# Moving the y copy behind the v bank's wait, and the GELU table load behind the last y copy

## What was changed

`y_out(b, c - 1)` copies the y of the group before to `y_hi`. It stood ahead of the sigmoid of the decay; now it stands behind the wait for the bank of v, ahead of the copy of v. VectorE's program is not changed: it does `y_lo` of group c - 1 ahead of the decay work of group c. The load of the GELU table stood between the first and the second transposed chunk of an FFN; now it follows the last `y_out` of a row, ahead of the third chunk.

```diff
             def ffn(f, begun):
 
                 t1_out(f, 0)
-                load_table(ACT.Gelu)
                 t1_out(f, 1)
                 begun()
                 t1_out(f, 2)
@@
                                ACT.Copy).then_inc(s_mse, 1)
-                if c >= 1:
-                    y_out(b, c - 1)
                 src = bank(JOB_A)
                 act.activation(decay[:], src, ACT.Sigmoid, bias=two[:]).then_inc(s_ina, 1)
                 src = bank(JOB_V)
+                if c >= 1:
+                    act.wait_ge(s_y, KC * b + c)
+                    y_out(b, c - 1)
                 act.activation(vt[:], src, ACT.Copy).then_inc(s_ina, 1)
@@
                 def begun():
                     y_out(b, KC - 1)
+                    load_table(ACT.Gelu)
```

## The program it belongs to

```python
# x: (4, 512, 512) f32; one gated-memory attention between two half FFNs
x = x + 0.5 * ffn(layernorm(x))      # top-2 of 8 experts per batch row, 16 heads
x = x + attn(layernorm(x))
x = x + 0.5 * ffn(layernorm(x))
# attn:
proj = x @ w_in.T                    # q, k, v, a, g
q = q * rsqrt(mean(q * q) + eps)     # per head
k = tanh(k); a = clip(sigmoid(a + 2.0), 0.6, 0.9995); u = k * v
prefix = cumprod(a)                  # per chunk of 64 tokens
acc = cumsum(u / maximum(prefix, 1e-6))
mem = prefix * (state + acc)         # scan over chunks
y = gate * (q * mem) + (1 - gate) * v            # gate = sigmoid(g)
out = y @ w_out.T
# ffn: softmax router over the whole row, gelu(x @ w1 + b1) @ w2 + b2 per head, + x, @ w3 + b3
```

## The kernel as it stood

| what | value |
|---|---|
| time, median of 3 runs | 568.76 us (568.16 to 569.97) |
| time of the profiled execution | 568.16 us |
| span of its trace | 566.4 us |
| busy: TensorE, VectorE, ScalarE, GpSimd | 504.7, 405.5, 231.6, 137.1 us |
| TensorE busy, 265 to 333 us (a projection stage, third row) | 67.30 of 68 us |
| TensorE busy, 333 to 372 us (the end of that row) | 37.26 of 39 us |
| TensorE busy, 372 to 440 us (the last attention) | 67.98 of 68 us |
| TensorE busy, 440 to 566 us (the second FFN) | 106.85 of 126 us |

### Its profile

The page is one execution under the profiler, slowest core; times in us unless marked ns, Lnnn a source line. Parts: engine busy times, 40 slices in busy tenths (PEclk is TensorE's granted clock), DMA queues, the critical chain, the costliest instruction groups (busy, mean ns, idle before and its releaser), DMA issues.

```text
span 566.4 us, 9049 instructions
## 1 busy us (share of the span) xinstructions
PE 504.7 (89%) x3372; PEld 359.9 (64%) x3372; DVE 405.5 (72%) x778; ACT 231.6 (41%) x390; POOL 137.1 (24%) x145
## 2 busy tenths in 40 slices
PE   0546899999999999999999999999999647999997
PEld 0533676566686666768666676866667634677776
DVE  4869886996864786686578568658877468988752
ACT  0145554324725223471433336243343238656540
POOL 5140013364001224401222430133331102221220
PEclk9886999999999999999999999999999888899999
DMA  8995004000002000010200000035535520013112
GB/s 339 409 368 242 1 0 169 0 1 1 37 20 92 3 0 2 1 38 20 93 0 0 0 0 37 19 130 196 193 142 185 217 75 2 20 59 110 49 46 93
DMA packets 15796, 48.21 MB, mean 85 GB/s; under 512 B 1168, under 2 KB 1168, under 8 KB 14224
## 3 DMA queue, kind: packets, MB, share of 16 engines
q1 hardware_dynamic: 15760, 47.73, 22.4%
HBM read 39.34 MB, written 8.39 MB: 84 GB/s over the span
## 4 chain that ended last, share of the span: by engine, by line
PE 73%; DVE 11%; issue 6%; SPq 3%; POOL 3%; DMA 3%; ACT 1%; DVEq 0%; POOLq 0%
PE bank L727 11%; PE bank L728 10%; PE bank L732 10%; PE bank L408 10%; PE bank L410 9%; PE bank L409 9%; DMA route_w<-in_switch_w 3%; SPq L434 2%; POOL rs L1131 2%; DVE h_lo L1341 2%; PE bank L562 2%; PE bank L531 2%; PE bank L638 1%; DVE h_hi L1340 1%; PE bank L674 1%
## 5 line engine op out<-in xcount | busy, mean ns | idle before, releaser
L727 PE MATMUL bank<-xh,win_hi 128*128 128x512 f32 x300 | 133.7, 446 | 0.0
L728 PE MATMUL bank<-xl,win_hi 128*128 128x512 f32 x300 | 118.1, 394 | 0.0
L732 PE MATMUL bank<-xbf,win_lo 128*128 128x512 bf16 x312 | 85.2, 382 | 0.0
L1131 POOL TENSOR_TENSOR rs<-ms,neg_half 128x16 f32<-128x16 f32 x16 | 49.9, 3116 | 143.9 <-ACT ms L951 143.9
L727 PEld LDWEIGHTS bank<-xh,win_hi 128*128 128x128 f32 x300 | 56.4, 188 | 21.0 <-issue 3.2
L728 PEld LDWEIGHTS bank<-xl,win_hi 128*128 128x128 f32 x300 | 56.5, 188 | 11.1
L1118 POOL TENSOR_TENSOR xa<-xa,tables 128x512 f32<-128x512 f32 x28 | 38.6, 1392 | 69.2 <-DVE z_lo L1359 36.5
L408 PE MATMUL bank<-w_hi,z_hi 128*128 128x512 f32 x128 | 51.7, 404 | 0.0
L410 PE MATMUL bank<-w_hi,z_lo 128*128 128x512 f32 x128 | 50.1, 391 | 0.0
L409 PE MATMUL bank<-w_lo,z_hi 128*128 128x512 f32 x128 | 50.0, 391 | 0.0
L732 PEld LDWEIGHTS bank<-xbf,win_lo 128*128 128x128 bf16 x312 | 25.5, 98 | 35.5 <-issue 21.3
(11 more groups left out here) (199 smaller groups left out, 1000.8 us busy)
## 6 DMA issues: line engine op xcount, KB each, us to landing
raw<-in_w_in SPq DMA_DIRECT2D x4, 1280.0 KB, 10.3
route_w<-in_switch_w SPq DMA_DIRECT2D x4, 1280.0 KB, 5.4
route_w<-in_switch_w SPq DMA_DIRECT2D x9, 512.0 KB, 15.4
xa<-in_x SPq DMA_DIRECT2D x4, 1024.0 KB, 5.3
route_w<-in_switch_w SPq DMA_DIRECT2D x2, 2048.0 KB, 15.6
out<-x SPq DMA_DIRECT2D x16, 256.0 KB, 2.0
x_dram<-x1p SPq DMA_DIRECT2D x12, 256.0 KB, 2.0
xa<-x_dram SPq DMA_DIRECT2D x3, 1024.0 KB, 6.1
```

The lines of the kernel that those rows point to most:

```text
L727: pe.matmul(bank[:], win_hi[:, c, r, k, :], xh[:, k, :], start=(k == 0), stop=False)
L728: pe.matmul(bank[:], win_hi[:, c, r, k, :], xl[:, k, :], start=False, stop=False)
L732: mm = pe.matmul(bank[:], win_lo[:, c, r, k, :], xbf[:, k, :], start=False, stop=(k == KC - 1))
L1131: pool.tensor_tensor(rs[:], ms[:], neg_half[:], ALU.pow).then_inc(s_rs, 1)
```

## On the chip

Slower: a run takes 1.0% more time than it did.

The changed kernel takes 574.43 us (median of 6 runs, 573.85 to 575.01) against 568.56 us before (median of 6 runs, 567.09 to 569.97). That is 5.87 us more, a ratio of 1.0102 with a 95% interval of 1.0086 to 1.0119. The profiled execution took 573.66 us, and its span is 571.9 us against 566.4 us. The forecast was 570.9 us, in a range of 569.0 to 572.3 us: the side was right and the size was not.

What follows compares the result with a forecast made beforehand. The prediction took TensorE to bound the kernel where the change acts. It summed losses of 1.4 + 0.3 + 0.7 = 2.4 us, some perhaps absorbed, and forecast 570.9 us, range 569.0 to 572.3.

Steps and rivals of the forecast that it cites:

- TensorE bounds the kernel and only slack could be used up: Projection stages: TensorE is busy 67.98 of 68 us, so moving ScalarE's work there can gain almost nothing.
- the late chain is nearly absorbed in the middle rows: Middle rows: VectorE's decay chain starts 3.1 us later; about 2.5 us of idling before the q product nearly absorbs it.
- a stretched scan: Two groups of each row: decay scan meets GpSimd's bias additions, 2.00 us instead of 1.23, y 0.8 us later.
- looked only at GELU: Row ends: late y makes GELU up to 0.5 us later, three times; half counted, 0.7 us.
- the table load by itself costs nothing: Third transposed chunk moves from 338.93 to about 339.3; the following GELU had 0.8 us of idle time.
- The last attention: LayerNorm statistics fill the gap after late y_lo; q product 2.5 us later; 1.4 and 0.3 us counted.
- The stall: Last attention: last y_lo ends at about 437.9, TensorE wants it at 436.54; new stall of about 1.4 us.
- The wait ahead of the sums of q squared: Last attention: later statistics hold ScalarE's normalising before the last group by 0.4 us, 0.3 counted.
- The term for the middle rows: Stretched decay scans delay y and GELU in three rows; half of the delay counted, 0.7 us.

## Review

### Why the prediction was right in its direction and wrong in its size

**The main cause.** The change delays ScalarE's copy of y by about 3 us, and VectorE, which works in order, has to form the remainder of y from it before it starts the decay chain of the next group. In the middle rows the late chain runs into GpSimd's bias additions, which costs 3.33 us at the three row ends; in the last attention the LayerNorm statistics stand between it and the q product, which costs 2.19 us. Nothing on ScalarE got slower. With VectorE's remainder put behind the first decay scan, and ScalarE's program exactly as changed, the kernel took 569.45 us beside 568.58 of before; with the change as it stands it took 574.43 us. In the trace with the remainder moved both losses were gone. The 0.9 us that were left lie in other stretches.

**That TensorE bounds the kernel and only slack could be used up.** This held. No stage got faster in a way that could be put down to the change.

**That the late chain is nearly absorbed in the middle rows.** This was the step that failed. It was reasoned that the 2.5 us for which VectorE idled ahead of the q product take up the 3.1 us. They do when nothing else changes. But the chain moved from a time in which GpSimd computed the reciprocal root into the one in which it adds a bias to the residual. The clip of the decay went from 0.42 to 1.49 us and an operation on 8 columns from 0.18 to 1.15 us, so y came 2.2 us later, where the prediction had counted on 0.8 from a stretched scan. It is worked out so: its last operation moved from 336.42 to 340.27 us, less the 1.63 us by which the row end began later. With GpSimd's additions cut to 8 columns behind the same late copy, y came only 0.2 us later, worked out in the same way (337.00 us, less 0.41), so the absorption itself was judged rightly and the collision was not.

The prediction had foreseen a collision, but named the decay scan as its victim, on one stretched scan of the first row, and counted 0.7 us for three rows. In five of the six groups the scan kept its 1.22 to 1.23 us: in the last group of the third row the additions had ended 0.07 us before it started. Only in the third group of the first row did it take 2.27 us, where it had taken 2.00 before. The victims were the two short operations ahead of it, and the price was 3.33 us where 0.7 were counted, the part of the table load behind the late y included.

The rows of before could have told this. The clip at 325.74 us, moved by 3.1 us, starts at 328.84 us, already inside the additions that begin at 328.64 us. And the operation on 8 columns had been stretched twice before the change, to 0.90 and 0.89 us, in the second group of the second and the third row, while GpSimd spread its factors (1.23 and 1.24 us instead of 1.04). With the additions cut from 512 to 8 columns the change cost the row ends nothing (88.41 us for the three, 88.40 before) and the kernel took 571.62 us; the same cut in the kernel before made no difference (568.83 against 568.88 us).

**How the late y reaches TensorE at a row's end.** The prediction looked only at GELU. The first path is another: VectorE's next remainder, that of the first transposed chunk, stands behind the last y operation, and TensorE waited 0.94 us for it ahead of the first expert matmuls. With the y copy moved alone and the table load at its old place the row ends still lost 2.72 of 3.33 us, and the kernel took 573.59 us.

**That the table load by itself costs nothing.** This held: moved alone, it gave 569.19 us beside 568.58, with the interval of the ratio from 0.9990 to 1.0014. But the two parts of the change aren't independent. Behind a late y the load ends late, and TensorE waits 0.4 to 0.6 us per row end for GELU's output. The trace of the kernel with the y copy alone shows 0.61 us less over three row ends.

**The last attention.** The mechanism was right: a late remainder of y, then the LayerNorm statistics, then a late q product and a stall of TensorE ahead of the last group's y. The stall was forecast at 1.4 us and measured at 1.45. The wait ahead of the sums of q squared was forecast at 0.3 and measured at 0.38. Both the remainder and TensorE's need for it came about 0.5 us later than forecast, since the wait at the sums of q squared delays the whole last group, so the stall kept its size. The whole stage lost 2.19 us where 1.7 were counted. By the starts of its matmuls TensorE was 0.46 us late from the sums of q squared on, 2.07 us from the first matmul that reads the last y, and 2.19 us at the end, so nearly all of it lies at the two places that were forecast, and each is a little dearer than the wait that the view shows. With the statistics put ahead of the wait the stage was back at 78.74 us (78.73 before), and the kernel took 572.43 us.

**The sum.** Forecast: 1.4 + 0.3 + 0.7 = 2.4 us. Traces: 3.33 + 2.19 + 0.5 - 0.5 = 5.5 us, the last two terms being the end and the start of the kernel. The term for the middle rows was too small by 2.6 us, and this alone takes the time out of the range. The last attention was too small by 0.5 us.

**What stays open.** After the first routing matmul the kernels with the late y copy spent 125.5 to 126.1 us in their traces, those without it 124.8 to 125.2. In part of this stretch TensorE's granted clock differs: 0.82 from 470 to 476 us before, 0.64 from 475 to 481 us in the matching stretch after, which is in part the lower of its two levels (1.2 GHz, granted clock 0.50) and in part the higher (2.4 GHz, 1.00). In the 6 us ahead of it TensorE was busy for 3.1 us before and 3.0 us after, both at 0.50. One profile per kernel doesn't tell whether the change brings this about or a shift of any kind would, and no run took it apart.

The Trainium skill, in SBUF — State Buffer, section "Who interferes with whom", says that VectorE and GpSimd share a pair of SBUF ports with an exclusive lock, that `tensor_scalar` in a two-port mode and a VectorE instruction with two SBUF inputs can contend for it, and that with a two-port mode whoever issues first holds the pair for its whole instruction while the other is fully blocked. The rows on the additions agree: the two `tensor_scalar` operations went from 0.42 and 0.18 to 1.49 and 1.15 us inside the additions (which went from 2.52 to 3.15 us), and the two-input remainder of y went from 0.69 to 1.00 us while GpSimd spread its factors. Not every overlap costs: the same clip (0.42 us) and the same remainder (0.69 us) ran before inside GpSimd's 2.91 us for the reciprocal root on 128x16 and kept their times. Which mode the clip ran in is shown by no trace here, so that the ports are the reason is not shown; that the overlap with the additions is, the runs with short additions show.

### What to carry to other kernels

When a copy on one engine is moved later, follow it to the engine that reads it, find what stands behind that reader in program order, and ask which operation of a third engine the shifted chain will now overlap. An operation of a few columns can lose as much to such a collision as one of 512 columns, so look at the short operations too, not only at the long one that an earlier row showed stretched, and shift every operation of the chain by the delay before naming the one that will be hit. A change of order that is free while its neighbour is on time (here the table load) should be priced again with the neighbour late.

### What the runs showed of the hardware

- An operation of VectorE on 8 columns takes 0.18 us by itself and 1.15 us inside two 512-column additions of GpSimd; the 512-column clip takes 0.42 and 1.49 us. With GpSimd's additions cut to 8 columns both are back at 0.18 and 0.42 us in five of the six groups.
- VectorE's scan over 512 columns took 1.22 to 1.23 us right behind the additions, and 2.27 us in the one group of the changed kernel where it overlapped them.
- Inside the 2.91 us that GpSimd takes for the reciprocal root on 128x16, VectorE's clip and remainder of y kept 0.42 and 0.69 us. What GpSimd runs decides whether an overlap costs, not only that it is busy.
- VectorE's busy time rose by 11.6 us with the same 778 instructions: time in which an operation is held up counts as busy. With GpSimd's additions cut to 8 columns behind the same change it was 404.6 us, beside 405.5 us before. A rise of busy time without more work can be a sign of such a collision.
